# Two attention blocks on eight cores: x's second channel half, first 512 columns, and the first half's key and value weights change places on the load queue

## The diff under test

On SyncE's queue the third and the fourth load change places. Before, the order was x (0, 0), x (0, 1), w0 half 0, x (1, 0), x (1, 1), w0 half 1; after, it is x (0, 0), x (0, 1), x (1, 0), w0 half 0, x (1, 1), w0 half 1. The loads behind them and the work of all other engines are the same.

```diff
         @block.sync
         def _(sp):
-            for c in range(CH):
-                for j in range(NJ):
-                    sp.dma_start(xs[:, c, chunk(j)], x[c, :, chunk(j)]).then_inc(x_loaded[c][j], 16)
+            def load_x(c, j):
+                sp.dma_start(xs[:, c, chunk(j)], x[c, :, chunk(j)]).then_inc(x_loaded[c][j], 16)
+
+            def load_w0(c):
                 sp.dma_start(w0[:, c, :], w0_kv[:, c, :]).then_inc(w0_loaded[c], 16)
+
+            load_x(0, 0)
+            load_x(0, 1)
+            load_x(1, 0)
+            load_w0(0)
+            load_x(1, 1)
+            load_w0(1)
             sp.dma_start(w0q[:, :, :], w0_q).then_inc(w0q_loaded, 16)
```

## The computation

```python
def block0(x):
    q, k, v = split(W_qkv @ group_norm(x, 32 groups))
    k = softmax(k, axis=positions)
    att = k @ v.T                       # per head, 32 x 32
    return x + W_proj @ (att.T @ q) + b_proj

def block1(y):
    q, k, v = split(W_qkv1 @ group_norm(y, 8 groups))
    q = softmax(q, axis=positions)
    k = softmax(k, axis=channels of a head)
    ctx = k @ v.T
    return y + group_norm(W_out @ (ctx.T @ q) + b_out, 8 groups)
```

## Baseline

| | us |
|---|---|
| time, median of 2 runs | 80.61 |
| lowest, highest | 80.15, 81.06 |
| profiled execution, its own time | 79.94 |
| its span on the slowest core, core 4 | 78.2 |
| spans of cores 0 to 7 | 76.9, 77.5, 76.4, 76.8, 78.2, 77.1, 76.8, 77.4 |
| busy on core 4: PE, DVE, ACT, POOL | 63.0, 46.6, 31.7, 22.7 |

### Profiler output for the unedited kernel

One profiled execution on the slowest core, in us unless ns is written; L12 is line 12 of the kernel. 1 busy time (PEld: TensorE's weight loads), 2 busy tenths in 40 slices (PEclk: granted clock), 3 DMA queues, 4 the chain that ended last, 5 costly groups with the idle time before them and its releaser, 6 DMA issues.

```text
span 78.2 us, 1625 instructions; the slowest of 8 cores (76.4 to 78.2 us)
## 1 busy us (share of the span) xinstructions
PE 63.0 (81%) x650; PEld 53.3 (68%) x650; DVE 46.6 (60%) x124; ACT 31.7 (41%) x59; POOL 22.7 (29%) x36
## 2 busy tenths in 40 slices
PE   0861999999999959999979999999999889951000
PEld 0851978997999826889867998999995546841000
DVE  0036479266952342567569268698998962897910
ACT  3233081040898400653265034099975512005800
POOL 6060405260000890000026020008974430004600
PEclk9999999999999999999999999999999999999855
DMA  0969997000000000000000000000000000000374
GB/s 7 260 73 239 353 412 266 3 0 8 0 0 0 8 0 0 0 0 8 4 0 0 0 0 0 0 4 0 8 0 0 0 8 0 0 0 0 133 246 157
DMA packets 2167, 4.30 MB, mean 55 GB/s; under 512 B 368, under 2 KB 368, under 8 KB 2160
## 3 DMA queue, kind: packets, MB, share of 16 engines
q1 hardware_dynamic: 2016, 4.20, 17.1%
q10 hardware_dynamic: 144, 0.01, 0.1%
HBM read 3.15 MB, written 1.05 MB: 54 GB/s over the span
## 4 chain that ended last, share of the span: by engine, by line
PE 64%; DVE 14%; DMA 6%; ACT 4%; POOL 3%; issue 3%; SPq 0%; DVEq 0%; ACTq 0%; POOLq 0%
PE psum L454 15%; PE psum L234 8%; PE psum L281 8%; DMA xs<-x 6%; PE psum L397 6%; DVE gn_raw L550 5%; PE psum L345 4%; PE psum L352 3%; PE psum L371 3%; PE psum L430 3%; PE psum L443 2%; PE psum L309 2%; PE psum L475 2%; POOL gn_rstd L942 2%; POOL k L979 1%
## 5 line engine op out<-in xcount | busy, mean ns | idle before, releaser
L942 POOL TENSOR_TENSOR gn_rstd<-gn_var,half_neg 128x1 f32<-128x1 f32 x6 | 3.7, 613 | 25.0 <-DVE gn_var L572 25.0
L454 PE MATMUL psum<-w_hi,yn_hi 128*128 128x256 f32 x32 | 9.4, 293 | 0.0
L454 PE MATMUL psum<-w_hi,yn_lo 128*128 128x256 f32 x32 | 9.0, 282 | 0.0
L454 PE MATMUL psum<-w_lo,yn_hi 128*128 128x256 f32 x32 | 9.0, 281 | 0.0
L550 DVE BATCH_NORM_STATS2 gn_raw<-psum 128x6 f32<-128x512 f32 x8 | 5.5, 690 | 2.6 <-PE psum L397 1.8
L454 PEld LDWEIGHTS psum<-w_hi,yn_hi 128*128 128x128 f32 x32 | 6.0, 188 | 0.2
L454 PEld LDWEIGHTS psum<-w_lo,yn_hi 128*128 128x128 f32 x32 | 6.1, 190 | 0.0
L965 POOL TENSOR_TENSOR w_lo<-w,w_hi 128x768 fp32r<-128x768 f32 x2 | 3.6, 1806 | 8.5 <-ACT w_hi L838 8.5
L550 DVE BATCH_NORM_STATS2 gn_raw<-xs 128x6 f32<-128x512 f32 x4 | 2.7, 688 | 5.6 <-DMA xs<-x 5.6
L454 PEld LDWEIGHTS psum<-w_hi,yn_lo 128*128 128x128 f32 x32 | 6.0, 187 | 0.0
L231 PE MATMUL psum<-avg_x 128*128 128x128 f32 x26 | 5.8, 398 | 0.0
(11 more groups left out here) (132 smaller groups left out, 166.7 us busy)
## 6 DMA issues: line engine op xcount, KB each, us to landing
xs<-x SPq DMA_DIRECT2D x4, 256.0 KB, 5.9
out<-result SPq DMA_DIRECT2D x4, 256.0 KB, 2.7
w<-w_qkv SPq DMA_DIRECT2D x1, 768.0 KB, 9.1
w<-w_kv SPq DMA_DIRECT2D x2, 256.0 KB, 7.0
w0q<-w_q SPq DMA_DIRECT2D x1, 256.0 KB, 7.5
p<-w_proj SPq DMA_DIRECT2D x1, 256.0 KB, 7.5
wo<-w_out SPq DMA_DIRECT2D x1, 256.0 KB, 8.9
vecs<-vectors ACTq DMA_DIRECT2D x1, 8.0 KB, 3.3
```

The costliest lines, as they stand in the source:

```text
L454: mm = pe.matmul(kv_bank(g, t), lhsT=y_part[:, c, tile(t)], rhs=w_part[:, c, g * KV:(g + 1) * KV], start=c == 0 and t % 2 == 0 and y_part ...
L942: pool.tensor_tensor(gn_rstd[:, s, c:c + 1], gn_var[:, s, c:c + 1], half_neg[:, :], ALU.pow).then_inc(gn_rstd_ready[s][c], 1)
```

## On the chip

Slower: a run takes 1.3% more time than it did.

| | before | after |
|---|---|---|
| median, us (runs) | 80.23 (10) | 80.95 (11) |
| lowest to highest | 79.05 to 81.20 | 80.31 to 81.97 |
| ratio to before | | 1.013, 95% interval 1.008 to 1.018 |
| profiled execution, its own time | 79.94 | 81.19 |
| spans of cores 0 to 7 | 76.9, 77.5, 76.4, 76.8, 78.2, 77.1, 76.8, 77.4 | 79.5, 78.3, 77.7, 78.1, 77.3, 76.7, 78.0, 77.1 |

The change costs 1.3% by the ratio, about 1.0 us; the two medians alone differ by 0.7 us. The ratio compares executions in which no die ran slow; in the profiled execution of after cores 0 to 3 were 1.0 us longer than cores 4 to 7 (medians 78.2 and 77.2 us) at a granted clock of 0.958 against 0.966, so its core 0 shows only what the wait looks like.

What follows compares the result with a forecast made beforehand. The prediction took the slowest core to set the time, with core 4's span unchanged. It added a quarter of core 5's 0.8 us delay: 80.6 + 0.2 = 80.8 us, range 80.1 to 81.6 us.

Steps and rivals of the forecast that it cites:

- cost nothing on the profiled slowest core: Core 4's first weight rounding, at 10.05 us: weights should land at about 9.0 us, 1.1 us before it can start.
- a core without margin, such as core 5: Core 5's weight rounding, started at 8.77 us: weights in the x chunk's place, landed 9.6 us, start it about 0.8 us later.
- that core's span grow by the same 0.8 us: Core 5's whole span: from 77.1 to 77.9 us, still below core 4's 78.2 us.
- a quarter: Kernel end, executions without a late second x chunk: a quarter of core 5's 0.8 us shows, 80.6 + 0.2 us.
- x's chunk gain nothing by coming earlier: Rounding and statistics of x's moved chunk: behind both weight roundings and the two low parts, after its landing in either order.
- The way named for a slower end: Fourth transfer later than the x chunk on already slow cores: 1.5 us beyond the margin on all gives about 82.3 us.

## Review

### Why the prediction was right in its range and short in its sum

The main cause of the measured 1.3% (ratio 1.013, 1.008 to 1.018; 80.23 to 80.95 us): with the first half's key and value weights fourth on the queue, ACT's scaled rounding of them waits for their landing, on five of eight cores in the trace, by up to 0.8 us. TensorE runs out of its matmuls without use and idles, and the first real products start later. On the core where it idled 0.82 us, the full clock was also granted later, at 15.5 us instead of 9.8, and all twelve first products ran at half speed. With the wait for these weights taken away and the changed load order kept, the kernel took 0.997 of before (0.991 to 1.002).

- The prediction let the change cost nothing on the profiled slowest core, which has 1.1 us to spare there. This was read rightly of that execution: core 4 was late by its second x chunk, at 10.05 us, and only for that reason had time to spare. It doesn't carry over. A core whose x is on time starts the rounding at about 8.5 to 9.1 us, and after the change the weights landed at 8.0 to 9.5 us.
- It said that on a core without margin, such as core 5, the weights land in the x chunk's old place at 9.6 us and the rounding starts 0.8 us later. The size was right for one core, and it was another: core 5 rounded on time, core 0 started its rounding at 9.33 us instead of 8.54. The five cores were late against gn_scale by 0.12 to 0.76 us more than the 0.26 us of before.
- It let that core's span grow by the same 0.8 us, from 77.1 to 77.9 us, still below 78.2. This is the step that failed. The prediction added the delay of the start and took the work behind it as fixed. On core 0 the first product started 0.79 us later, but the twelve first products then took 5.49 us instead of 3.35, since the full clock was granted at 15.5 us and not at 9.8, and the span grew from 76.9 to 79.5 us. What a core loses up to there it keeps: in all 64 core records of the eight profiled executions the span ended 63.8 to 65.4 us after the start of the twelfth product, while that start ran from 11.7 to 16.6 us. A part of this is scatter: before, with no gap, the time from the first to the twelfth product already ran from 2.95 to 4.30 us on the eight cores. The gap's own effect was then measured apart. With two matmuls without use taken out of the old order, TensorE idled 0.9 us with no load moved, and the kernel took 1.017 of before (1.009 to 1.024). Over all the profiled executions, the 16 cores with 0.8 us or more of idle time ahead of the first product took 4.74 us on average from the first to the twelfth (4.2 to 4.9), the 43 with less than 0.15 us took 3.45 us (2.6 to 4.4): 1.3 us more behind a gap of 0.8 us or longer. The five in between, 0.18 to 0.45 us, took 3.8 us.
- Of the 0.8 us it let a quarter show in the end: 80.6 + 0.2 us. The term was mis-sized: by the ratio it is about 1.0 us. Late weights are no exception on a core or two: in the profiled executions they were too late on 16 of 24 cores with the changed order, and on 9 of 32 with the old. The time is that of the slowest of eight cores, and what makes a core late (weights late, gap, late clock) falls on one core or another in every execution. That the 80.8 us forecast and the 80.95 us measured lie so near is luck, because the median of before, 80.61 us on the two runs known then, came to 80.23 us with more.
- It let x's chunk gain nothing by coming earlier, as its rounding and statistics stand behind the weights' in the order of ACT and DVE and the chunk has landed by then in either order. The result holds within the noise: with the wait for the weights gone, the changed order and the old one took 0.997 and 0.995. The reason holds in the profiled execution of before, but not in every one: with the old order and the wait for the weights taken away, ACT idled 0.3 to 0.7 us for this chunk on three cores. TensorE had no idle time from that.
- The way named for a slower end, the fourth transfer coming later than the x chunk did by 1.5 us beyond the margin, did not occur in the profiled execution of the change; the weights landed at 9.5 us at the latest. A lateness of that kind came when they were put fifth: landing at 11.6 us on the slowest core, 82.02 us in all, ratio 1.023.

The Trainium skill, "DMA: Bandwidth & Descriptors", Queues, rings and completion order, states that each DMA engine takes the descriptors of a ring in their order, and that a later one may still finish its write before an earlier one. In these traces the landings kept the order: on all eight cores, before and after, the fourth load landed after the third, after the change by 1.1 to 3.3 us. So here the exchange of two equal loads exchanged their places in the order of landing.

What stays open is how the 1.3% divides between the later start itself and the later full clock. With the gap filled by two more matmuls the changed order took 1.006 of before (1.002 to 1.010), so something may come back, though that interval touches the change's own (1.008 to 1.018). The filling also delays the first products of cores that would have been on time, and the old order with the same filling took 1.012 with an interval of 1.001 to 1.023.

### What to carry to other kernels

Order loads on a queue by the slack of their first use on the core that is on time, not on the slowest core of one trace: its slack may be an effect of the very delay that made it slowest. A short wait ahead of the first dense TensorE work is to be priced with the products behind it: here a gap of 0.8 us or longer went with 1.3 us more over the next twelve products. Filler matmuls that keep TensorE busy should cover the usual lateness of the operand that they bridge, but they have a price on the punctual cores: two more of them brought no gain over the kernel before in either order (1.006 and 1.012).

### What the hardware showed that was not expected

- TensorE's full clock is not granted at a fixed time. With no gap over 0.12 us ahead of the first product, the eight cores of before got it between 9.8 and 12.6 us, and all 43 such cores of the eight traces between 9.3 and 13.4 us. In the change, core 0 idled for 0.82 us and got it at 15.5 us; core 3 idled for 0.45 us and got it at 12.5 us, no later than cores without a gap. All 16 cores with 0.8 us or more of idle time got it at 12.9 to 16.5 us.
- Where a load lands depends on its place and scatters widely between cores of one execution. Over the eight traces, 256 KB in fourth place took 4.5 to 8.2 us from issue, in fifth place 5.9 to 8.95 us, with all eight cores loading at once. Even in the old order the weights, third on the queue, ended ACT's wait on three cores of one execution, by up to 0.7 us, and on two cores of another, by up to 0.8 us.
